# Attention tiles with the diagonal key blocks first, an earlier first output transpose, a later router, and a last V product on four banks

## The edit

Five things. (1) Within each query group the four diagonal key blocks come first, then the full ones; GpSimd's last weight loads, tied to diagonal steps, come earlier with them. (2) Chunk 0's (and 1's) attention output and the residual inputs of chunks 0 to 2 are loaded during the last head, and chunk 0 is transposed and evicted at its step 30, in banks 6 and 7. (3) The router's VectorE and ScalarE work for chunk i-2 runs early in step i, between the first and second quarter, where it stood at the end of step i-1. (4) The V product of the last three chunks cycles through banks 0 to 3; it stays on bank 3 for the others. (5) The last chunk is stored in four pieces.

```diff
+AT_STEP = 30
-    return [(qg, j, max(0, j - 4 * qg)) for qg in range(4) for j in range(4 * qg + 4)]
+    return [(qg, j, max(0, j - 4 * qg)) for qg in range(4)
+            for j in (*range(4 * qg, 4 * qg + 4), *range(4 * qg))]
+def at_bank(c):
+    return 4 if c else 6
+def v_bank(c, g):
+    return g if c >= NTC - 3 else 3
...
+                    if n == 4 * (NH - 1):
+                        e.wait_ge(S["pj_ev"], G_BASE[NH])
+                        for b in range(NAT):
+                            e.wait_ge(S[f"at_st{b}"], 16 * len(range(b, n + 1, NAT)))
+                        for c in range(NA):
+                            sync_load_at(e, c)
+                        for c in range(3):
+                            sync_load_x(e, c)
             for b in range(NAT):
                 e.wait_ge(S[f"at_st{b}"], 16 * len(range(b, 4 * NH, NAT)))
-            for c in range(NX):
-                if c < NA:
-                    sync_load_at(e, c)
+            for c in range(3, NX):
                 sync_load_x(e, c)
...
+        def sync_store_out(e, c):
+            parts = 4 if c == NTC - 1 else 1
+            w = D // parts
+            for g in range(parts):
+                e.wait_ge(S["out_ev"], 4 * c + 4 * (g + 1) // parts)
+                e.dma_start(out[128 * c:128 * (c + 1), w * g:w * (g + 1)],
+                            XRING[c % NX][:, w * g:w * (g + 1)]).then_inc(
+                    S[f"out_st{c % NX}"], 16)
...
                     for piece in FILL[h][n]:
                         pe_proj(e, *piece)
+                    if st == NS * (NH - 1) + AT_STEP:
+                        e.wait_ge(S["pj_ev"], G_BASE[NH])
+                        pe_at_transposes(e, 0)
...
-            e.wait_ge(S["at_ev"], 4 * NH)
-            pe_at_transposes(e, 0)
...
+                if i == 0 and g == 2:
+                    e.wait_ge(S["at_ev"], 4 * NH)
...
-                    if 4 * c + g >= 1:
-                        e.wait_ge(S["out_ev"], 4 * c + g)
+                    if c == NTC - 3:
+                        e.wait_ge(S["x2_ev"], 4 * NTC)
+                    if v_bank(c, g) == 3 and 4 * c + g >= 1:
+                        e.wait_ge(S["out_ev"], 4 * c + (0 if c >= NTC - 3 else g))
+                    elif c > NTC - 3:
+                        e.wait_ge(S["out_ev"], 4 * c + g - 3)
...
         def dve_out_step(e, i):
+            if i == NTC + 1:
+                dve_router(e, i - 2)
             for g in range(4):
+                if g == 1 and 2 <= i <= NTC:
+                    dve_router(e, i - 2)
...
-            if 1 <= i <= NTC:
-                c = i - 1
-                ...   (the body that is now dve_router, unchanged)
...
         def act_out_step(e, i):
+            if i >= 2:
+                e.wait_ge(S["m8_rdy"], i - 1)
+                e.activation(F(F_ESB, 32), PB(7, 0, NE), ACT.Exp, bias=ST(S_NEGM1), scale=1.0,
+                             accum_out=ST(S_ZR)).then_inc(S["re_act"], 1)
...
-            if 1 <= i <= NTC:
-                e.wait_ge(S["m8_rdy"], i)
-                ...
```

More of the change, by code:

```diff
@@ L377, in sync_program @@
                     c = i - 3
-                    e.wait_ge(S["out_ev"], 4 * (c + 1))
-                    e.dma_start(out[128 * c:128 * (c + 1), :], XRING[c % NX]).then_inc(
-                        S[f"out_st{c % NX}"], 16)
+                    sync_store_out(e, c)
                     if c + NX < NTC:
@@ L384, in sync_program @@
             for b in range(NX):
-                e.wait_ge(S[f"out_st{b}"], 16 * len(range(b, NTC, NX)))
+                e.wait_ge(S[f"out_st{b}"], 16 * (len(range(b, NTC, NX)) +
+                                                 (3 if b == (NTC - 1) % NX else 0)))
+        def sync_store_out(e, c):
[6 more added lines that the diff above has]
+                    S[f"out_st{c % NX}"], 16)
         def sync_load_kr(e, h):
@@ L608, in pe_at_transposes @@
                 for k in range(8):
-                    m = e.transpose(PBH(4 + half, 128 * k, 128),
+                    m = e.transpose(PBH(at_bank(c) + half, 128 * k, 128),
                                     B(P_AT + 2048 * (c % NA) + 1024 * half + 128 * k, 128),
@@ L636, in pe_out_step @@
                         e.wait_ge(S["zt_ev"], c + 1)
-                    if 4 * c + g >= 1:
-                        e.wait_ge(S["out_ev"], 4 * c + g)
+                    if c == NTC - 3:
[4 more added lines that the diff above has]
+                        e.wait_ge(S["out_ev"], 4 * c + g - 3)
                     for k in range(4):
-                        m = e.matmul(PB(3), B(P_ZT + 512 * (c % 2) + 128 * k, 128),
+                        m = e.matmul(PB(v_bank(c, g)), B(P_ZT + 512 * (c % 2) + 128 * k, 128),
                                      B(P_VA + 2048 * k + 512 * g, 512),
@@ L736, in pe_pv @@
                 e.wait_ge(S["pj_ev"], G_BASE[h + 1])
-            if j == 0 and gen >= 2:
+            if j == 4 * qg and gen >= 2:
                 e.wait_ge(S["at_ev"], gen - 1)
@@ L747, in pe_pv @@
                              B(p + 128 * i, 128), B(A_V + 2112 * (h % 2) + 132 * j, 129),
-                             start=(j == 0 and i // 2 not in opened), stop=False,
+                             start=(j == 4 * qg and i // 2 not in opened), stop=False,
                              skip_group_check=True)
@@ L874, in dve_out_step @@
                     e.wait_ge(S["out_pe"], 4 * c + g + 1)
-                    e.scalar_tensor_tensor(XR(c, g), PB(3), ST(S_F0 + c % 3), XR(c, g),
+                    e.scalar_tensor_tensor(XR(c, g), PB(v_bank(c, g)), ST(S_F0 + c % 3), XR(c, g),
                                            ALU.mult, ALU.add).then_inc(S["out_ev"], 1)
@@ new lines, in dve_router @@
+        def dve_router(e, c):
+            scp = PB(7, 0, NE)
+            m8, em, ga = F(F_RT, 8), F(F_RT + 32, 32), F(F_RT + 64, 32)
+            e.wait_ge(S["hu_pe"], c + 1)
+            e.max(m8, scp)
+            e.drain()
+            e.tensor_scalar_mul(ST(S_NEGM1), F(F_RT, 1), -1.0).then_inc(S["m8_rdy"], 1)
+            e.wait_ge(S["re_act"], c + 1)
+            e.scalar_tensor_tensor(em, scp, F(F_RT + 1, 1), F(F_ESB, 32), ALU.is_ge,
+                                   ALU.mult, accum_out=ST(S_S2G))
+            e.drain()
+            e.tensor_scalar(ST(S_DEN), ST(S_ZR), 1e-8, ST(S_S2G), ALU.mult, ALU.add)
+            e.drain()
+            e.reciprocal(ST(S_REC), ST(S_DEN))
+            e.drain()
+            e.tensor_scalar_mul(em, em, ST(S_REC))
+            e.drain()
+            e.scalar_tensor_tensor(ga, em, 1.0, F(F_AWB, 32), ALU.mult, ALU.mult,
+                                   accum_out=ST(S_GA))
+            if c >= 2:
+                e.wait_ge(S["zt_pe"], c - 1)
+            e.drain()
+            e.tensor_scalar(ST(S_F0 + c % 3), ST(S_GA), 0.2, 0.9, ALU.mult, ALU.add)
+            z = B(P_Z + 512 * (c % 2), 512).rearrange("p (s r) -> p s r", r=RK)
+            hu = PB(6).rearrange("p (s r) -> p s r", r=RK)
+            e.tensor_tensor(z, hu, em.unsqueeze(2).to_broadcast([128, NE, RK]),
+                            ALU.mult).then_inc(S["z_rdy"], 1)
@@ L980, in dve_gen @@
             qg, j, _ = STEPS[n]
-            if j < 4 * qg + 3:
+            if j != (4 * qg - 1 if qg else 3):
                 return
@@ L1119, in scalar_program @@
                         act_bound(e, h + 1)
-            act_at_out(e, 0)
+                    if st == NS * (NH - 1) + AT_STEP + 1:
+                        act_at_out(e, 0)
             for i in range(NTC + 2):
@@ L1129, in act_at_out @@
                     e.wait_ge(S["o_pe"], 4 * (c - 1))
-                e.activation(B(P_ATT + 2048 * (c % 2) + 1024 * half, 1024), PBH(4 + half),
+                e.activation(B(P_ATT + 2048 * (c % 2) + 1024 * half, 1024), PBH(at_bank(c) + half),
                              ACT.Copy).then_inc(S["ta_ev"], 1)
@@ L1168, in act_out_step @@
                     S["l2_rstd"], 1)
-            if 1 <= i <= NTC:
-                e.wait_ge(S["m8_rdy"], i)
-                e.activation(F(F_ESB, 32), PB(7, 0, NE), ACT.Exp, bias=ST(S_NEGM1), scale=1.0,
-                             accum_out=ST(S_ZR)).then_inc(S["re_act"], 1)
         with nc.Block() as block:
```

## The program it belongs to

```python
x = x + attention(layernorm(x))        # per core: x is 2048 tokens x 2048
x = x + routed_ffn(layernorm(x))

def attention(h):                      # 16 heads, 128 + 64 (rope part) wide keys, 128 wide values
    q = rmsnorm(h @ q_a_w) @ q_b_w
    kv = rmsnorm((h @ kv_a_w)[..., :512]) @ kv_b_w     # k_nope and v
    scores = q @ k.T / sqrt(192), causal
    return softmax(scores) @ v @ o_w

def routed_ffn(h):                     # 32 slots of rank 16, two kept per token
    sc = h @ Wr.T
    g = softmax(sc) * top2_mask(sc);  g = g / (g.sum() + 1e-8)
    out = sum over slots of g * (h @ U[slot]) @ V[slot]
    return out * (0.9 + 0.2 * (g @ sigmoid(attr @ Wa)))
```

## Baseline

| | us |
|---|---|
| median of 3 runs | 1642.25 (1640.29 to 1644.25) |
| the profiled execution's own time | 1645.26 |
| its span, slowest core (core 0) | 1643.5 |
| spans of the 8 cores | 1629.6 to 1643.5 |
| TensorE busy | 1507.2 (92%) |
| VectorE / ScalarE / GpSimd busy | 656.0 / 569.4 / 240.1 |
| granted TensorE clock, mean of core 0 | 0.98 |

### One profiled run, no edit

How to read it: one execution, slowest core, us unless ns; L and a number is a source line. 1 busy time by engine, 2 the same in 40 slices (tenths; PEclk the granted TensorE clock), 3 DMA queues, 4 the chain that set the end, 5 groups by cost and what they waited for, 6 DMA issues and landing times.

```text
span 1643.5 us, 29667 instructions; the slowest of 8 cores (1629.6 to 1643.5 us)
## 1 busy us (share of the span) xinstructions
PE 1507.2 (92%) x10321; PEld 804.3 (49%) x10321; DVE 656.0 (40%) x1241; ACT 569.4 (35%) x963; POOL 240.1 (15%) x404
## 2 busy tenths in 40 slices
PE   3889999999899999999999999999849999999985
PEld 2444444444455555555555555555525444444442
DVE  5661222223433334443334433334304445545542
ACT  3541111100254545545555554555622122222210
POOL 1222333001110221211222111121200000000000
PEclk9999999999999999999999999999979999999996
DMA  9820222353920121210212110110491213322311
GB/s 241 245 42 8 38 37 38 84 102 69 160 37 18 37 43 37 40 26 21 46 34 46 33 31 23 37 34 21 71 227 72 77 75 119 121 95 106 116 52 77
DMA packets 61948, 116.41 MB, mean 71 GB/s; under 512 B 37616, under 2 KB 41840, under 8 KB 55152
## 3 DMA queue, kind: packets, MB, share of 16 engines
q0 software_dynamic: 12336, 38.94, 14.8%
q1 hardware_dynamic: 49472, 75.58, 13.7%
HBM read 124.09 MB, written 29.36 MB: 93 GB/s over the span
## 4 chain that ended last, share of the span: by engine, by line
PE 77%; DVE 6%; DMA 5%; DVEq 4%; issue 4%; ACT 3%; SPq 0%; POOL 0%; ACTq 0%; POOLq 0%
PE PS L512 20%; PE PS L702 14%; PE PS L629 8%; PE PS L724 7%; PE PS L746 7%; PE PS L726 6%; PE PS L668 4%; PE PS L640 3%; PE PS L696 3%; PE PS L691 3%; DMA AB<-kr_spill 2%; DMA AF<-x 2%; DVEq L897 1%; ACT AB L1116 1%; PE PS L650 1%
## 5 line engine op out<-in xcount | busy, mean ns | idle before, releaser
L1116 ACT ACTIVATE AB<-PS,AF 128x512 bf16<-128x512 f32 (+3 forms) x640 | 393.2, 623 | 330.3 <-PE PS L726 325.8
L512 PE MATMUL PS<-AB 128*128 128x512 bf16 x1536 | 335.2, 380 | 5.6 <-ACT AB L1011 5.6
L702 PE MATMUL PS<-AB 128*128 128x512 bf16 x1152 | 309.2, 380 | 8.4 <-DVE AB L936 8.2
L724 PE MATMUL PS<-AB 128*128 128x512 bf16 (+3 forms) x640 | 222.3, 347 | 28.4 <-ACT AB L1116 26.1
L512 PEld LDWEIGHTS PS<-AB 128*128 128x128 bf16 x1536 | 150.2, 98 | 188.0 <-issue 10.5
L629 PE MATMUL PS<-AB 128*128 128x512 bf16 x1024 | 232.2, 381 | 1.3 <-ACT AB L1130 1.3
L746 PE MATMUL PS<-AB 128*128 128x129 bf16 x2176 | 232.4, 220 | 0.8 <-POOL AB L444 0.8
L746 PEld LDWEIGHTS PS<-AB 128*128 128x128 bf16 x2176 | 167.1, 98 | 124.8 <-issue 19.5
L726 PE MATMUL PS<-AB 128*128 128x512 bf16 (+3 forms) x640 | 222.3, 347 | 0.0
L444 POOL TENSOR_TENSOR AB<-AB 128x128 bf16<-128x128 bf16 x256 | 120.8, 481 | 622.2 <-ACT AB L1116 621.6
L702 PEld LDWEIGHTS PS<-AB 128*128 128x128 bf16 x1152 | 111.1, 98 | 130.5 <-issue 14.0
(11 more groups left out here) (103 smaller groups left out, 1102.9 us busy)
## 6 DMA issues: line engine op xcount, KB each, us to landing
AB<-x SPq DMA_DIRECT2D x17, 1024.0 KB, 7.1
AF<-x SPq DMA_DIRECT2D x15, 1024.0 KB, 7.4
AB<-wab POOLq DMA_DIRECT2D x24, 512.0 KB, 5.6
out<-AB SPq DMA_DIRECT2D x9, 1024.0 KB, 3.9
AB<-ow POOLq DMA_DIRECT2D x16, 512.0 KB, 21.9
attn_spill<-AB SPq DMA_DIRECT2D x64, 128.0 KB, 1.9
AB<-attn_spill SPq DMA_DIRECT2D x16, 512.0 KB, 5.8
out<-AF SPq DMA_DIRECT2D x7, 1024.0 KB, 3.9
```

The costliest lines, as they stand in the source:

```text
L512: m = e.matmul(PB(2 + u % NU), B(weight_at(n) + 128 * k, 128), B(O_LN1 + 2048 * k + 512 * g, 512), start=(k == 0), stop=(k == 15), skip_gr ...
L702: m = e.matmul(PB(bank), B(w + 128 * k, 128), B(O_QLAT + 2048 * k + 512 * part, 512), start=(k == 0), stop=(k == size - 1), skip_group_che ...
L724: e.matmul(PB(st % 2, o, w), B(A_KN + 2048 * b + 128 * j, 128), B(A_QN + 2048 * b + q0, w), start=True, stop=False, skip_group_check=True)
L1116: e.activation(B(A_P + 512 * (st % NP) + o, w), PB(st % 2, o, w), ACT.Exp, bias=F(F_NB + h % 2, 1), scale=SCALE).then_inc(S["exp_act"], 1)
```

## Measured

The edit saved 2.8% of the run time.

The changed kernel takes 1596.33 us (median of 4 runs, 1595.34 to 1597.56). Against the kernel before, run beside it, the ratio is 0.9722 with a 95% interval of 0.9709 to 0.9736: 2.8% faster. The medians lie 46.9 us apart (1643.25 us for the kernel before, 4 runs); the interval stands for 43 to 48 us. The profiled execution took 1595.74 us, with a span of 1594.1 us on its slowest core (core 2) and 1587.4 to 1594.1 us over the cores.

What follows compares the result with a forecast made beforehand. TensorE was taken to bound the kernel, with only its waits to be won: 1642 - 16.5 (border) - 14 (router, steady steps) - 17.5 (tail with store) + 2 (key-block order) = 1596 us, range 1584 to 1609.

Steps and rivals of the forecast that it cites:

- the two terms of the last stage: Last stage: V product no longer waiting for VectorE in thirteen steps, 14 us; shorter tail with the last store, 17.5 us.
- the term of the border: Between last head and last stage: early load and transposes of chunk 0 save about 21.5 us, give back 5, net 16.5.
- The router: Steady steps of the last stage: V product's wait for VectorE, 1.1 us a step, lost in thirteen steps, 14 us.
- The tail: End of last stage: four banks and the router's new place end evictions about 16 us sooner, store pieces 1.5; 17.5 us.
- The order of key blocks: Sixteen heads: moves work within a head and removes none; 2 us lost, as three full blocks without projections end each head.
- The strongest way to a slower kernel: Each head's end: full blocks make TensorE wait about 3.5 us for exponentials, 56 us in all, near 1650; slower: chance 0.03.

## Looking back

### Why the prediction was right

The forecast was 1596 us and the kernel takes 1596.3. The direction and the two terms of the last stage are right, the term of the border is twice too large. That the total fits to the microsecond is luck: the overrated term and smaller underrated ones cancelled.

**The main cause.** Two of the five changes, both in the last stage, carry most of the 47 us: the later place of the router's small operations, and the four banks for the V product of the last three chunks. With the router's small operations put back to the end of the step before, the kernel took 1611.3 us, 15 us more; with the V product of the last chunks back on one bank, 1611.5 and 1611.9 us, 15.4 us more. The first lengthened the thirteen steady steps, in which output projections and V products alternate (311.5 us against 295.3), and left the tail behind the last projection as it was. The second lengthened only the tail (39.5 against 23.5).

**The router: predicted 14 us, measured 15.** The wait of the V product for VectorE, 1.1 us a step, was taken as lost in thirteen steps. It was, and the stretch shrank by 16.3 us. VectorE has one program order: an eviction that TensorE needs stood behind a chain of a dozen small operations that nobody needed yet. One quarter of a step later the same chain ran beside an output projection of 3.6 us.

**The tail: predicted 17.5 us with the store, measured 15.4 for the banks and about 1.5 for the store in pieces.** The stretch itself fell by 19.2 us. The prediction credited the banks and the router's place together. With four banks the router's place adds nothing, since the tail was 23.5 us with it put back too; on one bank it accounts for the 3.2 us between 42.7 us in the kernel before and 39.5 with one bank alone put back, as far as the two kernels can be compared. The Trainium skill, PSUM — Partial Sum Buffer, section "Summary: rules for kernel authors", says to target a different bank when one reads PSUM while a matmul runs. It gives no price; the traces here show 2.87 us a quarter on one bank and about 0.9 on four. Not all of that is the alternation: the four matmuls of a quarter took 1.86 us at the end of the tail on one bank, where TensorE had been waiting in between, and 1.03 us on four, so 0.83 us of each such quarter was the halved clock (the granted clock was 0.50 there and 1.00 with four banks). The wait for the eviction itself was 1.0 us of it.

**The border: predicted 16.5 us net, measured 8.2; this is the step that failed.** It took off the 21.5 us of waiting between the last head and the last stage and gave back 5 for everything the early reload would meet. With the early transposes taken out again the kernel took 1604.5 us. The wait had not gone; two thirds of it had moved, 20.4 us behind the last head before, 12.4 to 14.5 us within it after. The store that the reload needs took 22.2 us and the reload 13.0, amid 6.4 MB of weight loads. The contention was named beforehand and mis-sized: the profile of before already had the last store landing only after 14.7 us. Another order of the same transfers did not help: with the weight loads issued later, the reload came in time, TensorE waited 6.7 and 7.0 us for the weights in the first steps of the last stage, and the kernel took 1596.3 us again. With the loads of U and V left out, 4 of the 6.4 MB, it took 1581.6 us, 14.8 less. As far as these two runs show, the border is set by how much the DMA engines must move between the end of the last projections, which frees the memory, and the first two steps of the last stage, which use these weights. The Trainium skill, DMA: Bandwidth & Descriptors, section "Issuing engines are not separate DMA queues", says that transfers of all issuing engines end up on the same 16 engines and interleave. The traces agree: a store issued by SyncE took 22.2 us beside loads issued by GpSimd, against a median of 1.9 us in the whole kernel, and SyncE waited 21.8 us for it, but 1.5 us once those loads were issued later.

**The order of key blocks: predicted 2 us lost, measured 2.5 to 3.5 us gained, which the runs' spread does not settle.** In the median core nothing changed: less the wait for the reload of the attention output the heads took 759.9 us with the order put back and 759.8 with it. The strongest way to a slower kernel, 3.5 us a head of waiting for exponentials behind three full blocks, did not come up: TensorE's waits for the exponentials, from 440 to 1150 us on the slowest core, were 21.0 us on fourteen occasions before and 20.2 us on fourteen after. What the prediction did not see is the slowest core. With diagonal blocks last VectorE waits 35 to 48 us in all for the reload of the rope keys, and the heads take 755 to 766 us depending on the core; with them first it waits 12 to 28 us, and all cores agree within 1.4 us. With the order put back, the three cores on which one such wait reached 6.3 us or more took 762.7 to 766.0 us, the other five at most 759.9. That the wait causes the longer time is read from the traces and was not tested by itself.

Separately measured, the parts come to 15.0 + 15.4 + 8.2 + 1.5 + 3.0 = 43 of 47 us. The 3.2 us by which the router's place shortens a tail on one bank show in none of them, since each kernel had only one thing put back. Yet the sum is no exact account: not all runs were on the same chip, and against the kernel before that was run beside them the first three parts come out 1 to 2 us smaller each (ratios of 0.9805, 0.9804 and 0.9761 against 0.9722).

### What to carry to other kernels

A wait moved ahead of a stage is not a wait removed: ask which resource it stood for, and if it is the DMA engines, add up what they must move between the moment that frees the memory and the first use, and work out how long that takes before crediting the move. On an engine with one program order, put long chains of small operations where the next thing that another engine needs is furthest away. A product that alternates with its eviction on one bank costs both times in turn (here 1.86 us of matmuls and 1.0 us of waiting for each quarter); look for banks that are free at the end of a kernel.

### What the runs showed of the hardware

- The software queue's weight loads take about twice the engine time per MB counted: 20.5% of 75 us for 2.23 MB, so 6.9 us of all 16 engines per MB, against 32.6% for 8.00 MB, 3.1 us per MB, on the hardware queue. The count is that of the bf16 side; the kernel's source is f32, twice as large, and per MB read the two are about alike.
- Behind the stall of 14.5 us TensorE's work ran at half clock at first. In the changed kernel a matmul of 512 columns took 0.63 us up to 1204.6 us and 0.38 after; the granted clock read 0.50 and then 0.99, the levels of 1.2 and 2.4 GHz. This costs about 2 us. Read from the rows, 4.7 us of work at half clock could have taken 2.3 us less, an estimate. Read from another kernel, it is less: with the stall removed by issuing the loads later, the heads took 756.2 us in the median of the cores, against 759.8 us less the stall itself in the changed kernel. Of these 3.6 us, 1.9 is a mask that no longer waits, which leaves 1.7 for the clock.
- A store of 128 KB took 1.9 us in the median of the kernel and 22.2 us beside the weight loads. The Trainium skill, DMA: Bandwidth & Descriptors, section "Anatomy of one DMA — SWDGE (gpsimd) path", fits a transfer issued by GpSimd with 2.0 us and the bytes over 436 GB/s; for 128 KB that is 2.3 us, an estimate. This store is issued by SyncE, for which the fit is not meant; its median lies near it all the same, and the store beside the loads does not.
